# Deformable convolution kernel: the first image's first step in its own order, a turn ahead of the ninth tap, and narrower outer patches

### What is the reference?

```python
# x: 8 images of 128 channels, 64 x 64
x = x + L0(_gn(x), offset_w, offset_b, weight)   # modulated deformable convolution
x = x + L1(_gn(x), w1, w2)                       # spectral convolution
# L0: 3x3 taps, dilation 2, two groups of channels
om   = grouped_conv(x, offset_w) + offset_b      # 36 offset maps and 18 mask maps
mask = 2 * sigmoid(om[:, 36:])
val  = bilinear_gather(x, py + off_y, px + off_x) * mask   # per tap and pixel
out  = einsum('bgckhw,ogck->bohw', val, weight)
# L1: rfft2 -> low-frequency corners times dense complex weights -> irfft2
```

### What was edited?

It has three parts. The first step of image 0 leaves `all_images` and has an order of its own: TensorE turns and samples band 0 of image 0 before it touches the statistics of image 1, and VectorE copies those samples before `moments(1)`; VectorE's `hats(0, 2)` moves from ahead of the first sampling to behind the products of band 1. With it the loop's edge moves from in front of step 0 to in front of step 1. In `first_step` the seventh turn (tap 6) is issued ahead of the ninth tap of the offset maps, and ScalarE copies it ahead of `maps_bias`. In `sample`, patch 0 (padded columns 0 to 3) is computed only for the taps' columns kx 0 and 1, and patch 16 (columns 64 to 67) only for kx 1 and 2: 96 columns instead of 144 in each of their matmuls. The values left out lie outside of what `conv` reads; the copies from PSUM keep their size.

```diff
--- before.py
+++ after.py
@@ -172,11 +172,14 @@
 
             return PRIME + 51 * b + min(6 * t + 6, 51)
 
-        def all_images(eng, step):
+        def all_images(eng, step, first=None):
+
+            (first or step)(0, 0, True, True)
             with eng.Fori(0, B - 2) as b:
-                for t in range(TILES):
+                for t in range(1, TILES):
                     step(b, t, True, True)
-            for t in range(TILES):
+                step(b + 1, 0, True, True)
+            for t in range(1, TILES):
                 step(B - 2, t, True, False)
             for t in range(TILES):
                 step(B - 1, t, False, False)
@@ -377,10 +380,9 @@
             def first_step(b):
                 weights_turned(b, 1, range(2))
                 scale_weights(b)
-                weights_turned(b, 1, range(2, 6))
+                weights_turned(b, 1, range(2, 7))
                 maps_bias(b + 1, 0)
-                weights_turned(b, 1, (6, 7))
-                weights_turned(b, 1, (8,))
+                weights_turned(b, 1, range(7, TAPS))
                 for i in range(2):
                     maps_sorted(b + 1, 0, i)
 
@@ -429,8 +431,14 @@
                 maps_sorted(0, 1, i)
             act.wait_ge(s_edge, 16 * NEDGE)
             weights_turned(0, 0, range(TAPS))
-            first_rows(1)
-            all_images(act, step)
+
+            def first_of_all(b, t, prep, ahead):
+                upper_values(0, 0)
+                first_rows(1)
+                act.wait_ge(s_smp, sampled(0, 0))
+                first_step(0)
+
+            all_images(act, step, first_of_all)
 
         @block.vector
         def _(dve):
@@ -601,15 +609,22 @@
                 weights(0, 0, ky)
             for c in range(NCH):
                 measure(1, c)
-            moments(1)
-            variance(1)
-            shift(1)
-            bound(0, 0)
-            hats(0, 1)
-            hats(0, 2)
-            for ky in range(3):
-                weights(0, 1, ky)
-            all_images(dve, step)
+
+            def first_of_all(b, t, prep, ahead):
+                lower_values(0, 0)
+                moments(1)
+                variance(1)
+                shift(1)
+                hats(0, 1)
+                for ky in range(3):
+                    weights(0, 1, ky)
+                bound(0, 0)
+                for c in (2, 3):
+                    hats(0, c)
+                for ky in range(3):
+                    weights(0, 2, ky)
+
+            all_images(dve, step, first_of_all)
 
             dve.wait_ge(s_fm, 2 * B)
             dve.tensor_reduce(fcol[:], fmax[:], AX.X, ALU.max).then_inc(s_fl, 1)
@@ -646,9 +661,11 @@
                         if j == NPATCH:
                             continue
                         for d in range(DG):
-                            out = v_ps[h][g % 2][CG * d:CG * (d + 1), 0:432].rearrange("p (r c) -> p r c", c=12)
-                            ins = pe.matmul(out[:, k0:, 4 * slot:4 * slot + 4], patch[t % 2][64 * h:64 * h + 64, j, CG * d:CG * (d + 1)],
-                                            samp[64 * h:64 * h + 64, d, k0:, 4 * j:4 * j + 4], start=True, stop=True)
+                            out = v_ps[h][g % 2][CG * d:CG * (d + 1), 0:432].rearrange("p (y r c) -> p y r c", y=3, c=12)
+                            src = samp[64 * h:64 * h + 64, d].rearrange("p (y r) c -> p y r c", y=3)
+                            x0, x1 = 4 * (j == NPATCH - 1), 12 - 4 * (j == 0)
+                            ins = pe.matmul(out[:, k0 // 12:, x0:x1, 4 * slot:4 * slot + 4], patch[t % 2][64 * h:64 * h + 64, j, CG * d:CG * (d + 1)],
+                                            src[:, k0 // 12:, x0:x1, 4 * j:4 * j + 4], start=True, stop=True)
                     if slot == 2 or i == NPATCH - 1:
                         ins.then_inc(s_smp, 1)
 
@@ -742,8 +759,9 @@
                         turn_weights(b, 1, 2 * (k // 3) + 1)
                     if k == 0:
                         sampled_copied(b, 0)
+                    if k == 8:
+                        turn_weights(b, 1, 6)
                     maps_tap(b + 1, 0, k)
-                turn_weights(b, 1, 6)
                 turn_weights(b, 1, 7)
                 turn_weights(b, 1, 8)
                 sort_maps(b + 1, 0)
@@ -807,12 +825,17 @@
             pe.wait_ge(s_om, PRIME + 2)
             maps(0, 1)
             sort_maps(0, 1)
-            group_mean(1)
-            group_variance(1)
-            spread_mean(1)
             for k in range(TAPS):
                 turn_weights(0, 0, k)
-            all_images(pe, step)
+
+            def first_of_all(b, t, prep, ahead):
+                sample(0, 0, True)
+                group_mean(1)
+                group_variance(1)
+                spread_mean(1)
+                first_step(0)
+
+            all_images(pe, step, first_of_all)
             pe.wait_ge(s_fl, 1)
             pe.transpose(x_ps[0:1, 0:128], fcol[:], ident[:]).then_inc(s_flp, 1)
 
```

### What does the profiler show before the change?

The page is one execution under the profiler, slowest core; times in us unless marked ns, Lnnn a source line. Parts: engine busy times, 40 slices in busy tenths (PEclk is TensorE's granted clock), DMA queues, the critical chain, the costliest instruction groups (busy, mean ns, idle before and its releaser), DMA issues. The chain is left out here.

```text
span 2221.0 us, 66836 instructions
## 1 busy us (share of the span) xinstructions
PE 1999.6 (90%) x28053; PEld 1560.8 (70%) x28053; DVE 1348.9 (61%) x2064; ACT 887.6 (40%) x1685; POOL 131.1 (6%) x99
## 2 busy tenths in 40 slices
PE   4799999999999999999999997988887888787798
PEld 1577677677676777676776776976666666666688
DVE  4787687687687687786776862764334343434334
ACT  2454544544544543544644542622222222222243
POOL 3110010100010000010010000000000000000000
PEclk9899999999999999999999998989999999999999
DMA  6254354355254254363343333559999999999988
GB/s 206 77 170 115 93 157 129 84 153 141 71 162 134 71 171 123 82 174 109 102 120 101 88 100 135 232 198 419 416 412 419 414 413 416 417 414 415 413 332 331
DMA packets 122648, 484.65 MB, mean 218 GB/s; under 512 B 14064, under 2 KB 48112, under 8 KB 73200
## 3 DMA queue, kind: packets, MB, share of 16 engines
q1 hardware_dynamic: 120048, 463.52, 59.5%
q0 software_dynamic: 2304, 16.78, 1.8%
HBM read 429.65 MB, written 50.59 MB: 216 GB/s over the span
## 5 line engine op out<-in xcount | busy, mean ns | idle before, releaser
L361 ACT ACTIVATE samp<-turn_ps 128x512 f32<-128x512 f32 x624 | 347.6, 597 | 256.9 <-PE turn_ps L697 256.5
L526 DVE TENSOR_TENSOR outer<-rowh,near 128x768 f32<-128x768 f32 (+1 forms) x464 | 376.7, 872 | 115.2 <-PE turn_ps L697 115.2
L1331 PE MATMUL l_ps<-pool,xin 128*16 128x128 f32 x8192 | 277.6, 277 | 126.4 <-DMA pool<-wspec 120.2
L697 PEld LDWEIGHTS turn_ps<-table_ident,outer 128*128 128x128 f32 x2496 | 286.8, 142 | 148.1 <-issue 109.4
L650 PE MATMUL v_ps<-samp,patch 64*64 64x144 f32 x9248 | 331.5, 286 | 25.6 <-DVE val L493 14.9
L697 PE MATMUL turn_ps<-table_ident,outer 128*128 128x128 f32 x2496 | 343.8, 277 | 7.7 <-ACT samp L361 7.4
L336 ACT ACTIVATE val<-v_ps 128x432 f32<-128x432 f32 (+1 forms) x408 | 203.3, 504 | 367.6 <-PE v_ps L650 363.9
L650 PEld LDWEIGHTS v_ps<-samp,patch 64*64 64x64 f32 x9248 | 278.3, 134 | 82.5 <-issue 79.7
L1331 PEld LDWEIGHTS l_ps<-pool,xin 128*16 128x16 f32 x8192 | 204.9, 97 | 180.6 <-DMA pool<-wspec 150.9
L1243 DVE COPY xin<-l_ps 128x512 f32<-128x512 f32 x128 | 88.6, 692 | 366.9 <-PE l_ps L1331 283.7
L493 DVE COPY val<-v_ps 128x432 f32<-128x432 f32 (+1 forms) x384 | 218.0, 581 | 90.5 <-PE v_ps L650 75.0
(11 more groups left out here) (107 smaller groups left out, 1952.1 us busy)
## 6 DMA issues: line engine op xcount, KB each, us to landing
pool<-wspec SPq DMA_DIRECT2D x256, 1024.0 KB, 8.7
patch<-xn_scratch SPq DMA_DIRECT2D x288, 256.0 KB, 4.5
xn<-xq SPq DMA_DIRECT2D x64, 256.0 KB, 4.8
band<-x SPq DMA_DIRECT2D x64, 256.0 KB, 2.7
xn_scratch<-stage SPq DMA_DIRECT2D x64, 256.0 KB, 4.9
x_scratch<-band SPq DMA_DIRECT2D x64, 256.0 KB, 4.7
xin<-x_scratch SPq DMA_DIRECT2D x15, 1024.0 KB, 7.1
xraw<-x SPq DMA_DIRECT2D x7, 2048.0 KB, 8.5
```

The source lines that it names most:

```text
L361: act.activation(samp[:, :, 4 * k:4 * k + 4, 2 * (k % 3):2 * (k % 3) + W], turn_ps[bank(i, k)][:].rearrange("p (g r c) -> p g r c", g=DG, ...
L526: return dve.tensor_tensor(dst, rows[:, :, :, None].to_broadcast([128, n, WIN, WIN]), cols[:, :, None, :].to_broadcast([128, n, WIN, WIN]) ...
L697: ins = pe.transpose(turn_ps[bank(i, k)][:, 256 * g + 128 * j:256 * g + 128 * j + 128], src, ident[:])
L1331: ins = pe.matmul(m_ps[n % 2][32 * j:32 * j + 2 * B, q * C:(q + 1) * C], xs[n % 2][:, k, (1 - r) * B:(3 - r) * B], wt[:, k % (NB // 2), r, :],
```

### How long did it take before?

| | |
|---|---|
| time, median of 3 runs | 2226.78 us (2222.96 to 2227.33) |
| profiled execution: its time, its span | 2223.14 us, 2221.0 us |
| PE (TensorE) busy | 1999.6 us, 90% |
| DVE (VectorE) busy | 1348.9 us, 61% |
| ACT (ScalarE) busy | 887.6 us, 40% |
| sampling matmuls, L650 | 331.5 us busy, 25.6 us idle before |
| turns, L697 | 343.8 us busy, 7.7 us idle before |

### What happened to the run time?

The edit hardly moved the run time (+0.24%).

The changed kernel takes 2230.39 us (median of 17 runs, 2226.14 to 2234.16) against 2225.2 us of the kernel before in the same series (17 runs, 2221.68 to 2230.2). The ratio is 1.0024, with a 95% interval of 1.0017 to 1.0031: 5 us slower, where 20 us faster was forecast. The profiled execution took 2228.5 us, with a span of 2226.7 us; before, 2223.14 and 2221.0.

The account below looks back on a forecast made before the run. The prediction took TensorE to bound layer 0, with layer 1 starting only when layer 0 ends. Savings of 7 us (first image), 4 (turn) and 9 (patches) summed to 20 us, giving 2206.5 us, between 2200 and 2215.

Parts of the forecast that it names:

- the moved loop edge: Loop edge moved from step 0 to step 1: no term in the sum, only named as strongest way to a slower kernel.
- The first image: Start of image 0: turns at about 50 us, first step at about 76 instead of 85.4; net 7 us saved.
- The 2 us that were to be given back: Image 0, second sampling: hats of band 2 stand ahead of VectorE's copies, losing about 2 us.
- The turn: Seventh to ninth turns: a 0.97 us wait goes, 0.4 for the maps' bias comes; 0.6 us times 7, or 4 us.
- The patches: Outer patches in sampling, 96 columns instead of 144: two in each of 64 steps save 74 ns each, 9 us.
- The sum of the three parts: First image 7 us, turn 4 us and patches 9 us together save 20 us.
- The rival in the prediction: Moved loop edge: six trips lose 2.5 us each, short patches gain nothing, about 2231 us; chance of slower 0.02.

### Why was the prediction wrong?

**The step that failed: the moved loop edge was left out of the sum.** The prediction put the edge at nothing, and named it only as the unlikely way to a slower kernel, at 2.5 us a trip. It costs 6.58 us at each of five jumps in front of step 1 (167.11 us for an image with a jump, 160.53 without), where the old place cost 1.47 (163.30 against 161.83): 25.6 us, more than the three parts gained. That is the main cause. The kernel before with only its edge moved took 2250.03 us against 2223.66 us, 26.4 us slower; the changed kernel with the edge put back on TensorE alone, and four jumps instead of five, took 2208.99 us, 21 us less than with it moved.

**What the 6.6 us are.** First, TensorE's instructions come late behind its jump. At the first jump of the changed kernel a 16 KB packet of the instruction queue moved at 250.89 us, 2.95 us ahead of the first matmul of the sampling; at the other four it was 3.03 to 3.29 us. In the kernel before it was as long, 2.95 to 3.45 us. (The queue bears no engine's name; that these packets are TensorE's is read off their times.) How much of that is seen depends on the work that TensorE can still run behind its last wait. In front of step 0 these are about 4 us of convolution, and the gap was 0.23 to 0.72 us; in front of step 1 there are 2 us of sorting, which itself waits for ScalarE's bias, and the gap was 2.19 to 2.64 us. With 3.6 us of useless matmuls put there the gap was 0.15 to 0.64 us; with the edge in front of step 2, behind five taps of convolution, 0.40 to 0.82 us. Second, the head of the loop came in two pieces: 22 matmuls, a second gap of 1.24 to 1.44 us, and then the rest. The next packet moved only 0.04 to 0.16 us behind the first of the 22 matmuls, and the second piece began 2.35 to 2.79 us behind that packet. 32 instructions more ahead of the loop left 6 matmuls ahead of that gap, and 72 more removed it at all five jumps and brought the time to 2214.81 us, although the 72 do nothing. Third, in these gaps the granted clock fell from 1.00 to 0.50, that is from 2.4 to 1.2 GHz, and the sampling behind them ran slowly. Where the second gap was gone, it took 6.14 to 6.17 us with a lowered clock and 4.76 us without: some 1.4 us at a jump. In the changed kernel a jump's price comes on average to 2.4 us of first gap, 1.3 of second, and 2.7 us by which the matmuls of the sampling took longer than 4.77 us: 6.4 of the 6.6 us.

So the place is only part of the price. Of the 5.1 us by which a jump became dearer (1.47 to 6.58 us), 3.0 went when the loop's head was moved in the instruction stream (6.58 to 3.58 us with the 72 instructions); the other 2.1 us stayed with the place in front of step 1.

The Trainium skill, Runtime: NRT & Kernel Launch, section "Instruction fetch mechanics", says that instructions are fetched in sequence, in blocks of 16 KiB (256 instructions), and that a taken branch to a block that isn't at hand has to wait for its fetch. The traces agree: the changed kernel's 240 instruction packets carry 3.93 MB, 16.4 KB each, and the second gap moved by as many instructions as were put ahead of the loop. The length of the wait is from the traces.

**Why the page before didn't warn.** It listed 2.3 us of waits on "issue" for the sampling, 0.23 to 0.72 us at a jump. That was taken for the price of a jump; it was what the convolution left uncovered.

**The first image: right, and too small.** Forecast: 7 us, by sampling image 0 ahead of the statistics of image 1. Measured: 10.6 us at the third band (118.05 to 107.45 us). The wait of 10.64 us of TensorE for VectorE's copies went, and the first step began at 72.91 us instead of 85.39, 12.5 us earlier, where about 9 were forecast. The 2 us that were to be given back, because VectorE's hats stand ahead of its second copies, came out as 1.9 us, but mostly elsewhere. 1.3 us went in the first step itself (17.06 instead of 15.73 us): behind its wait of 8.28 us the granted clock was 0.50 until 74.8 us and 0.67 on average from there to 77 us, and the first two turns took 1.97 us instead of 1.09. In the second sampling TensorE lost 0.29 and 0.42 us, with VectorE's copies beginning at 91.83 us.

**The turn: wrong.** Forecast: 0.6 us in each of seven images, the old wait of 0.97 us less a new one of 0.4 us for the maps' bias. The waits came so: 0.89 us before and 0.48 after, in the image whose loop ends without a jump. But from the end of the sampling (start of the turns) to the next sampling it took 15.65 us before (1063.78 to 1079.43) and 15.61 after (1071.07 to 1086.68). The turn that was taken out of a pair and the ninth tap that was taken out of a row of three are longer apart than together: PE's timeline, after and before.

```profile
1079.64 1.96 PE L682 MATMUL v_ps<-xpad,wof 64*32 64x512 f32 x32
1081.53 0.66 PE L714 MATMUL turn_ps<-table_ident,outer 128*128 128x128 f32 x4
1082.12 1.09 PE L682 MATMUL v_ps<-xpad,wof 64*32 64x512 f32 x16
1083.14 1.09 PE L714 MATMUL turn_ps<-table_ident,outer 128*128 128x128 f32 x8
1084.71 2.04 PE L694 MATMUL v_ps<-select,om 128*128 128x108 f32 x16 [0.48 <-ACT om L346]
```

```profile
1072.34 2.82 PE L665 MATMUL v_ps<-xpad,wof 64*32 64x512 f32 x48
1075.09 1.09 PE L697 MATMUL turn_ps<-table_ident,outer 128*128 128x128 f32 x8
1077.07 0.66 PE L697 MATMUL turn_ps<-table_ident,outer 128*128 128x128 f32 x4 [0.89 <-ACT samp L361]
1077.56 1.93 PE L677 MATMUL v_ps<-select,om 128*128 128x108 f32 x16
```

From the seventh tap to the sampling these are 7.04 us after and 7.09 before; without the waits, 6.56 against 6.20. In the five images behind a jump, where the old wait was 0.97 us, this stretch took 7.17 us before, and 7.04 in five images of the changed kernel with its edge in front of step 2: 0.13 us an image, not 0.6. By the starts, the three taps cost 0.16 us more, the three turns 0.10, and the sorting, which now begins behind a wait, 0.10. So the half of the wait that went (0.89 to 0.48 us) was spent on splitting the rows; that it is the change between two kinds of matmul that costs was not tried by itself.

**The patches: right.** Forecast: 74 ns for each of two patches, 0.15 us a step and 9 us in all. Measured: a step from one sampling to the next takes 16.59 us instead of 16.75 (140.62 to 157.21, and 134.80 to 151.55), 0.16 less, or 10 us in 64 steps; the sampling itself 4.77 instead of 4.93 us.

**The sum of the three parts: close, in part by luck.** They were to gain 20 us. The changed kernel took 5 us more than the kernel before, and the kernel before with only its edge moved 26 us more, so with the edge moved in both the three parts gained 21 us. The first image gave 3.6 us more than forecast and the turn some 3 to 4 us less.

**The rival in the prediction** had the right place and the wrong price. It had six trips lose 2.5 us each while the short patches gained nothing, 2231 us. That 2230.39 us was measured is luck: the patches gained what was forecast, and each of five jumps cost 5.1 us more than at the old place.

### What carries over to other kernels?

A loop's edge has a price of its own, and it depends on the place and on where the loop's head falls in the instruction stream: put the jump where the busiest engine still has some us of work that waits for nothing, and choose the place for each engine, since each has its own loop. A small gap at the old place is not the price at a new one. Before a rotated loop is judged, compare an iteration that ends in a jump with the one that leaves the loop.

### What was not expected of the hardware?

- 72 instructions that do nothing, once ahead of the loop, were worth some 15 us (2230.39 to 2214.81 us), by moving the loop's head in the instruction stream. A change of the prologue's length can therefore move the time of a kernel with jumps by as much as a real gain.
- The two pieces of the loop's head started 2.4 to 3.0 us apart, whether 6, 22 or 65 matmuls ran between: 260.60 and 263.12 with 6, 253.84 and 256.78 with 22, 393.26 and 396.20 us with 65 (the kernel with TensorE's edge put back). With 65 the gap was only 0.49 us, because 2.45 us of work stood in it.
- Gaps of this size set the granted clock from 1.00 to 0.50, but not each time: behind 2.12 and 2.26 us alone it stayed at 1.00, behind 2.40 to 2.53 us alone it fell.
- VectorE can be late behind its own jump, too: in the changed kernel with every edge back in front of step 0 its first copy behind a jump began 1.64 us later than ScalarE's of the same sampling (395.89 against 394.25 us). In the kernel before, with the same place of the edge, both began at 244.33 us. Whether the difference is where VectorE's loop head lies in its instructions was not tried.
